# A packed output projection, a causal mask on GpSimd, and earlier first loads

**Profile.** How to read it: one execution, slowest core, us unless ns; L and a number is a source line. 1 busy time by engine, 2 the same in 40 slices (tenths; PEclk the granted TensorE clock), 3 DMA queues, 4 the chain that set the end, 5 groups by cost and what they waited for, 6 DMA issues and landing times. The chain is left out here.

```text
span 1317.9 us, 29188 instructions
## 1 busy us (share of the span) xinstructions
PE 1184.6 (90%) x9266; PEld 677.4 (51%) x9267; DVE 872.5 (66%) x1493; ACT 718.7 (55%) x1585; POOL 296.7 (23%) x275
## 2 busy tenths in 40 slices
PE   3998987999999999999999999999998429999997
PEld 1655552443544544444534444444442318999997
DVE  7443327778768768768768867867861636666765
ACT  1554550767567567566566566666666514444443
POOL 5433330001202202202202202202202421111111
PEclk9999995999999999999999999999999659999999
DMA  3599951747438437437536635634401646666663
GB/s 128 218 296 261 353 233 53 129 68 125 70 62 142 73 54 123 98 54 120 101 53 109 113 53 105 117 53 96 76 2 57 232 157 229 237 227 230 224 232 112
DMA packets 85381, 180.36 MB, mean 137 GB/s; under 512 B 11534, under 2 KB 52177, under 8 KB 79058
## 3 DMA queue, kind: packets, MB, share of 16 engines
q1 hardware_dynamic: 81874, 171.24, 52.2%
q0 software_dynamic: 3456, 8.46, 1.8%
HBM read 91.36 MB, written 46.35 MB: 104 GB/s over the span
## 5 line engine op out<-in xcount | busy, mean ns | idle before, releaser
L683 DVE TENSOR_REDUCE nm<-psA 128x1 f32<-128x640 f32 (+3 forms) x512 | 510.8, 1017 | 156.5 <-PE psA L987 153.6
L943 ACT ACTIVATE wide<-psS 128x512 f32<-128x512 f32 (+1 forms) x896 | 451.3, 573 | 245.2 <-PE psS L1007 126.4
L1004 PE MATMUL psS<-W 104*128 104x512 bf16 (+3 forms) x1024 | 298.7, 347 | 25.0 <-ACT wide L943 23.8
L1016 PE MATMUL psO<-wide,W 128*32 128x512 f32 (+3 forms) x2048 | 229.3, 532 | 0.0
L1004 PEld LDWEIGHTS psS<-W 104*128 104x128 bf16 x1024 | 92.4, 98 | 241.3 <-ACT wide L943 183.3
L985 PE MATMUL psA<-W 96*128 96x512 bf16 x512 | 201.8, 394 | 12.2 <-PEq L178 7.5
L986 PE MATMUL psA<-W 96*128 96x128 bf16 (+3 forms) x512 | 157.3, 307 | 0.0
L1344 ACT ACTIVATE g<-fH,b1T 128x128 f32<-128x128 f32 x320 | 91.5, 369 | 117.7 <-PE fH L1433 112.3
L1433 PE MATMUL fH<-hh,wide 128*128 128x128 bf16 x1920 | 122.1, 221 | 5.0 <-DVE hh L1370 5.0
L1433 PEld LDWEIGHTS fH<-hh,wide 128*128 128x128 bf16 x1920 | 115.2, 99 | 7.4 <-issue 5.7
L987 PE MATMUL psA<-mask_q,identb 128*128 128x128 bf16 x512 | 115.1, 225 | 0.0
(11 more groups left out here) (167 smaller groups left out, 1384.2 us busy)
## 6 DMA issues: line engine op xcount, KB each, us to landing
wide<-W SPq DMA_DIRECT2D x40, 1024.0 KB
W<-qk_parts SPq DMA_DIRECT2D x192, 128.0 KB, 5.2
qk_parts<-part SPq DMA_DIRECT2D x16, 1152.0 KB, 5.4
v_quads<-vs SPq DMA_DIRECT2D x8, 2048.0 KB, 7.6
W<-v_quads SPq DMA_DIRECT2D x32, 512.0 KB, 6.9
W<-qk_parts SPq DMA_DIRECT2D x192, 64.0 KB, 4.6
stage<-in_L_ffn_w_dram SPq DMA_DIRECT2D x16, 512.0 KB, 7.6
wide<-in_L_ffn_w_dram SPq DMA_DIRECT2D x4, 2048.0 KB, 7.8
```

The costliest lines, as they stand in the source:

```text
L683: dve.tensor_reduce(nm[q % 2][:, i, h:h + 1], ps[:, 0:TM + (i + 1) * P], AX.X, ALU.max, negate=True).then_inc(row_read, 1)
L943: act.activation(pr[g % 2][:, h, 512 * k:512 * k + width(bank)], psS[cols_r.bank(kind, "exp", q, u, k)][:, 0:width(bank)], ACT.Exp).then_i ...
L1004: ins = pe.matmul(ps[:, at:at + nq], ks[q][0:SROWS + MROWS, h, kb * P:(kb + 1) * P], qs[q][0:SROWS + MROWS, h, q0:T], start=True, stop=not ...
L1016: ins = pe.matmul(psO[32 * h:32 * h + 32, q0:T], vq[q][:, kb, h, :], pr[g % 2][:, h, at:at + T - q0], start=kb == 0, stop=kb == KB - 1)
```

**Old kernel.**

- median of three runs: 1319.89 us (1318.75 to 1320.24)
- profiled execution, its time and its span: 1319.6 us, 1317.9 us
- busy share: TensorE, VectorE, ScalarE, GpSimd: 90%, 66%, 55%, 23%
- TensorE's granted clock, mean: 0.956

**Task.**

```python
# B=8, T=512, D=256, 16 heads of 16; keys = 512 of ctx, then 512 of x
xn = layernorm(x)
q, kv = xn @ Wq, concat(ctx, xn) @ Wkv
dots = q k^T * 16**-0.5;  dots[key j > query i + 512] = -inf
x = x + tanh(g_xattn) * (softmax(dots) v @ Wout + bout)
h = layernorm(x)
e, score = argmax, max of softmax((h @ w_red) @ normalised(wg)^T)   # 8 experts
x = x + tanh(g_ffn) * score * (gelu(h @ w1[e] + b1[e]) @ w2[e] + b2[e])  # 256 -> 1024 -> 256
```

**Modification.** The sums of the exponentials now fill all 16 spare columns of v for every quad. Each quad's output is copied to one of two buffers `raw`, from which SyncE's transfers pack 16 partitions per head into `pk`, two blocks of 128 partitions in all, and store the sums to DRAM; there they are loaded as a 128x64 tile, inverted by one VectorE instruction, stored again and broadcast into `hT`. GpSimd multiplies and the output projection contracts two blocks of 128 instead of four partly empty ones. The bias is added to the residual rows by GpSimd. The places of the tail move 8 to 15 steps later. The key-side mask matmuls go; GpSimd instead zeroes the exponentials on the wrong side of the diagonal, and the values matmuls of those blocks wait for it. In setup, the first two batches' rows and the projection weights are loaded, and one `vs` buffer is filled; the copies of the selection rows into `ks` move from ahead of the first moments to after the first two batches.

```diff
@@ project
+        def first_loads(sp):
+            load(sp, 0, 0)
+            sp.dma_start(wq_s[:], ...)
+            sp.dma_start(wkv_s[:], ...)
+            load(sp, 1, 1)
+        def fill(pool, p):
+            pool.memset(vs[p][:], 1.0).then_inc(ones_set, 1)
+        before(first_loads, lambda pool: fill(pool, 0))     # runs setup
...
-                select(0)
-                select(1)
                 moments(0, 0)
                 normalise(0, 0)
-                select(2)
-                select(3)
                 batches(dve, body)
@@ project, VectorE's body, at its end
+                    if isinstance(i, int) and i == 0:
+                        select(2 * p)
+                        select(2 * p + 1)
@@ attend
-        TAIL_ROW = {(1, 2): 0, (1, 4): 1, (1, 6): 2, (1, 8): 3, (2, 13): 7, (3, 5): 8}
-        TAIL_COL = {(2, 6): 4, (2, 8): 5, (2, 10): 6}
+        TAIL_ROW = {(1, 10): 0, (1, 12): 1, (1, 14): 2, (2, 0): 3, (3, 4): 7, (3, 12): 8}
+        TAIL_COL = {(2, 12): 4, (2, 14): 5, (3, 1): 6}
@@ attend, SyncE
+                def repack(n, q):
+                    sp.wait_ge(o_out, n + 1)
+                    for h in range(HQ):
+                        o, r = 64 * (q % 2) + DH * h, raw[q % 2]
+                        sp.dma_start(pk[q // 2][o:o + DH, :], r[32 * h:32 * h + DH, :]).then_inc(pk_in[q % 2], 16)
+                        sp.dma_start(sums_d[HQ * q + h:HQ * q + h + 1, :], r[32 * h + DH:32 * h + DH + 1, :]).then_inc(pk_in[q % 2], 16)
+                def collect(tb):
+                    for p in range(2):
+                        sp.wait_ge(pk_in[p], 2 * PK * (tb + 1))
+                    sp.dma_start(lc[:], sums_d.rearrange("h (c n) -> (h c) n", c=CH)).then_inc(l_in, 16)
+                def spread(tb):
+                    sp.wait_ge(l_inv, tb + 1)
+                    sp.dma_start(inv_d.rearrange("h (c n) -> (h c) n", c=CH), li[:]).then_inc(l_st, 16)
+                    sp.wait_ge(l_st, 16 * (tb + 1))
+                    for k in range(KC):
+                        for h in range(P // DH):
+                            o = P // DH * k + h
+                            sp.dma_start(hT[DH * h:DH * (h + 1), k, :], inv_d[o:o + 1, :].to_broadcast([DH, T])).then_inc(r_in, 16)
...
                             load_v(sp, ar, v_d, bn, qn)
+                        if q == 1 and not first:
+                            sp.wait_ge(ot_done, KC * b)
+                        if not (first and q == 0):
+                            repack(n - 1, (q - 1) % QUADS)
+                        if q == 0 and not first:
+                            collect(b - 1)
...
                             send_shift((q + 1) % QUADS, cols_r.count(b, kind, "shift", q))
+                        if q == 0 and not first:
+                            spread(b - 1)
...
                 sp.wait_ge(row_out, 16 * NB * (B - 1))
+                repack(B * QUADS - 1, QUADS - 1)
+                collect(B - 1)
+                spread(B - 1)
                 for w in range(4):
...
                     load_w1(sp, c, w1, w, w1_in)
@@ attend, GpSimd
                 def divide(tb):
-                    for q in range(QUADS):
-                        pool.wait_ge(r_out, QUADS * tb + q + 1)
-                        pool.tensor_tensor(ot[q][:], raw[q][:], hT[:, q % 2, :], ALU.mult).then_inc(ot_done, 1)
+                    pool.wait_ge(x_in, 16 * (tb + 1))
+                    pool.tensor_tensor(xres[:], xres[:], c["boutb"][:].unsqueeze(1).to_broadcast([P, NB, D]), ALU.add).then_inc(xb_done, 1)
+                    pool.wait_ge(r_in, 16 * (P // DH) * KC * (tb + 1))
+                    for k in range(KC):
+                        pool.tensor_tensor(ot[k][:], pk[k][:], hT[:, k, :], ALU.mult).then_inc(ot_done, 1)
+                def clear(b, kind, q, g):
+                    for k, at in enumerate((0, 512) if g == 2 else (0, 2 * P)):
+                        diagonal = pr[g % 2][:, :, at:at + P]
+                        pool.wait_ge(col_read, cols_r.count(b, kind, "exp", q, 4 * g + 3, k if g == 2 else 0))
+                        pool.sem_inc(passed_pool, 1)
+                        pool.affine_select(out=diagonal, in_=diagonal, compare_op=ALU.is_ge, fill=0.0, base=0,
+                                           pattern=[[0, HQ], [1, P]], channel_multiplier=-1).then_inc(cleared, 1)
@@ attend, VectorE: four reciprocals of 128x128 and four shuffles per batch become
+                def inverse_sums(tb):
+                    dve.wait_ge(l_in, 16 * (tb + 1))
+                    dve.reciprocal(li[:], lc[:]).then_inc(l_inv, 1)
@@ attend, TensorE
-                                        qs[q][0:SROWS + MROWS, h, q0:T], start=True, stop=not causal)
-                        if causal:
-                            ins = pe.matmul(ps[:, at:at + P], c["identb"][:], c["mask_k"][:], start=False, stop=True)
+                                        qs[q][0:SROWS + MROWS, h, q0:T], start=True, stop=True)
...
                     pe.wait_ge(col_read, exped)
+                    if g >= 2:
+                        pe.wait_ge(cleared, 4 * n + 2 * (g - 2) + parts[-1] + 1)
...
-                    for q in range(QUADS):
-                        ins = pe.matmul(ps[:, 0:D], ot[q][:, n * P:(n + 1) * P], c["wout"][:, q, :], start=q == 0, stop=q == QUADS - 1)
+                    for k in range(KC):
+                        ins = pe.matmul(ps[:, 0:D], ot[k][:, n * P:(n + 1) * P], c["wout"][:, k, :], start=k == 0, stop=k == KC - 1)
```

More of the change, by code:

```diff
@@ L20 @@
 HQ = HEADS // QUADS
-SN = DH // QUADS
+CH = 8
+PK = 16 * 2 * HQ
 NB = T // P
@@ L126, in load_v, with project @@
                  v_d[bass.ds(b, 1), :, q * 1024:(q + 1) * 1024].rearrange("a p n -> p (a n)")).then_inc(ar.v_in[q], 16)
-def project(nc, c, ar, x, ctx, wq, wkv, parts_d, v_d):
+def project(nc, c, ar, x, ctx, wq, wkv, parts_d, v_d, before):
     with ExitStack() as s:
@@ L176, in batches, with load @@
                 body(B // 2 - 1, p, p == 1)
+        def load(sp, b, p):
+            sp.dma_start(xc[p][:, 0:NB, :], ctx[bass.ds(b, 1)].rearrange("a (n p) d -> p (a n) d", p=P)).then_inc(x_in[p], 16)
+            sp.dma_start(xc[p][:, NB:KB, :], x[bass.ds(b, 1)].rearrange("a (n p) d -> p (a n) d", p=P)).then_inc(x_in[p], 16)
+        def first_loads(sp):
+            load(sp, 0, 0)
+            sp.dma_start(wq_s[:], wq.rearrange("(c p) n -> p c n", p=P)).then_inc(w_in, 16)
+            sp.dma_start(wkv_s[:], wkv.rearrange("(c p) n -> p c n", p=P)).then_inc(w_in, 16)
+            load(sp, 1, 1)
+        def fill(pool, p):
+            pool.memset(vs[p][:], 1.0).then_inc(ones_set, 1)
+        before(first_loads, lambda pool: fill(pool, 0))
         with nc.Block() as block:
@@ L180, in _ @@
             def _(sp):
[L181 to L188, removed]
                 def store(b):
@@ L202, in _ @@
                         sp.wait_ge(tr_done, 4 * b + 4)
-                        load(b + 2, b % 2)
+                        load(sp, b + 2, b % 2)
                     store(b)
@@ L226, in rstd @@
                     pool.tensor_tensor(rs[:], ve[:], c["mhalf"][:, 0:NB], ALU.pow).then_inc(rstd_done, 1)
-                for p in range(2):
-                    pool.memset(vs[p][:], 0.0).then_inc(ones_set, 1)
-                    pool.wait_ge(ones_set, (1 + QUADS) * p + 1)
-                    for q in range(QUADS):
[L232 to L235, removed]
+                rstd(0)
+                fill(pool, 1)
                 def body(i, p, last):
@@ L333, in body @@
                     if isinstance(i, int) and i == 0:
-                        act.wait_ge(ones_set, (1 + QUADS) * (p + 1))
+                        act.wait_ge(ones_set, p + 1)
                     wait(act, v_st[p], 16 * i)
@@ L413, in low_w1, with attend @@
     return eng.tensor_tensor(lo, t, hi, ALU.subtract)
-def attend(nc, c, ar, x, w1, b1, w2, parts_d, v_d, rows_d):
+def attend(nc, c, ar, x, w1, b1, w2, parts_d, v_d, sums_d, inv_d, rows_d):
     N_M = 2
@@ L436, in attend @@
         mT = [sb(f"mT{p}", [MROWS, T], BF16) for p in range(2)]
-        osb = sb("osb", [P, T], F32)
-        lsum = sb("lsum", [P, T], F32)
-        ot = [sb(f"ot{q}", [P, T], F32) for q in range(QUADS)]
+        raw = [sb(f"raw{p}", [P, T], F32) for p in range(2)]
+        pk = [sb(f"pk{k}", [P, T], F32) for k in range(KC)]
+        ot = [sb(f"ot{k}", [P, T], F32) for k in range(KC)]
+        lc = sb("lc", [P, T // CH], F32)
+        li = sb("li", [P, T // CH], F32)
         xres = sb("xres", [P, NB, D], F32)
@@ L470, in attend @@
         skip = sb("skip", [1, E], F32)
-        ge, gs = (a[0:1, 0:TILES * E].rearrange("p (t e) -> p t e", e=E) for a in (lsum, osb))
-        b1n = osb[0:E * FC, 0:P]
+        ge, gs = (a[0:1, 0:TILES * E].rearrange("p (t e) -> p t e", e=E) for a in raw)
+        b1n = raw[1][0:E * FC, 0:P]
         te = sb("te", [1, TILES], F32)
@@ L488, in attend @@
         col_done, col_read = sem("col_done"), sem("col_read")
-        pv_done = sem("pv_done")
```

(112 more changed lines are left out.)

10 lines of the change are left out of this document (2 added, 8 removed).

**Predicted.** The prediction took attention to be bound by TensorE's instruction stream, with ScalarE and VectorE waiting for it. From 1319.9 us it took 46 for attention and 5 for the start and added 20 at the end: 1289 us, range 1266 to 1310.

**Outcome.** New time over old: 0.9639, so faster.

The kernel after takes 1272.05 us as the median (1270.99 to 1272.85), against 1319.87 before: a ratio of 0.9639, with a 95% interval of 0.9622 to 0.9655. The profiled execution spans 1271.1 us, 46.8 less than the 1317.9 before.

A forecast was written before the change was run, and what follows sets the result against it.

The forecast's parts named there:

- Mask matmuls: Attention on TensorE: 512 key-side matmuls removed, counted at 55 ns each by spacing, not the listed 220 ns: 28 us gained.
- Projection: Attention on TensorE: four blocks fall to two, half of 64.8 us; seven of eight batches, some overlap: 23 us gained.
- VectorE's relief: Attention: VectorE loses its reciprocals and shuffles; mentioned without a size of its own.
- The 5 us that the forecast took off the sum of TensorE's two terms: Attention: 46 us taken of 51, since ScalarE would end some of the waits instead.
- GpSimd's clears: Added in attention: should finish before the values matmuls get to them; no size given.
- The late transfers: Attention: SyncE or clears late, TensorE waits some 8 us per batch, 56 over seven, about 1345 us; slower 0.11.
- The start: Before attention: 7.91 us of selection copies move, loads come earlier, a memset lengthens setup: 5 us gained.
- The end: Ahead of the W1 loads: 24 issues of 0.48 us and three landings at an estimated 3 us: about 20 us lost.

**Why the prediction was right, and what it missed.**

The forecast was faster, 1289 us, with 1266 to 1310 as the range; 1272.05 was measured.

**The main cause.** Attention became 64.0 us shorter because three kinds of work left the pace-setting engines: the key-side mask matmuls and half of the projection's matmuls left TensorE, and the reciprocals and shuffles left VectorE. Put back into the kernel after one at a time, they cost 25.3, 21.3 and 13.4 us, and all three at once 62.1 us: 1334.15. Their sum, 60.0, shows that they did not hide one another, and with all three back attention took 816.5 us, as long as before (816.05). The start gave 5.4 us more, and the end took 22.6 back.

**Mask matmuls, right.** The forecast took 55 ns for each of 512 matmuls, their spacing, and not the 220 ns that the profile lists as their duration: 28 us. Measured were 25.3 us, 49 ns each; by the listed duration it would have been 113. The Trainium skill, page TensorE: Matmul & The Clock Gate, section Back-to-back issue gap, gives an isolated spacing of N / 2.4 + 2.5 ns, by which 128 columns would take an estimated 56 ns, and about 81 ns in a stream that loads weights for each matmul. The measured 49 ns, which are net of what the clears had cost, and the 0.05 us from the start of one to the next matmul's in the trace of the kernel before (528.58 to 528.63), are near the first and far from the second.

**Projection, right.** 23 us were forecast for half of its matmuls in seven batches, and 21.3 were measured when the kernel after issued each of them twice.

**VectorE's relief, the term that was mis-sized.** The forecast named the lost reciprocals and shuffles and gave them no price, so that this term stood at nothing. The eight instructions per batch put back cost 13.4 us, so this step was wrong by up to 13 us. The thought behind it, that TensorE alone sets the pace, was too simple: TensorE waits for VectorE to free one of two score banks, and with a reciprocal of 0.94 us between two maxima the weight loads of the row scores waited 24.8 us in all, not 9.2. It is partial, though: about 2 of 6.6 us per batch were on the path. Since the eight stood one to three steps earlier in that run than in the kernel before, 13.4 is a price at those steps. The 5 us that the forecast took off the sum of TensorE's two terms, because ScalarE would end some waits, came out by their size: 46 us were left, and 25.3 and 21.3 make 46.6. That it was ScalarE which ended the waits is not shown.

**GpSimd's clears, right.** The forecast had them finish before the values matmuls get to them. The 128 clears take 0.64 us each, and these matmuls wait 1.6 us for them in the whole kernel, 1.55 of it at the very end of attention, where nothing hides it.

**The late transfers, feared and not seen.** The strongest way to a slower kernel was that SyncE's many transfers come late and TensorE waits 8 us per batch. From 260 to 940 us, within attention, TensorE never waits for the normalised outputs, and once for the shifted rows (engine, tile and line, waited for; us in total, times, longest):

```profile
PEld psS L1025 <- DMA W<-mT: 0.6, 1, 0.6
```

The later places of the tail left room for this. In one batch of the kernel after, GpSimd's multiplications and the projection's first matmuls stand so:

```profile
612.59 2.50 POOL L665 TENSOR_TENSOR ot<-pk,hT 128x512 f32<-128x512 f32 x2 [4.92 <-DMA hT<-inv_sums]
...
618.89 1.08 PE L1047 MATMUL psA<-wout,ot 128*128 128x256 f32 x4
```

The outputs are ready at 615.09, 3.8 us ahead of their use. At the old place, eight steps earlier (21.7 us are 16 steps), TensorE would have come some 7 us too early: an estimate from these rows, as no run has the kernel after with the old places. By themselves the new places are no gain: the kernel before with them alone took 1357.31 us, 37.9 more, because GpSimd there waits 7.3 us for the scattered rows before it can add the sums that VectorE stops for.

**The start, right in sum.** 5 us were forecast and 5.35 measured in the two traces. Which of its parts (earlier loads, the moved selection copies, the longer setup) gave how much was not tried, and other runs with the same start come to attention up to 1.7 us later.

**The end, right in sum, not in its parts.** 20 us were forecast to be lost there, and 22.6 were. The kernel after without the last batch's round trip through DRAM took 1256.09 us, so the round trip costs 16.0. Its three landings took 1.4 to 1.8 us from the start of an issue (957.66 to 959.06, 959.06 to 960.83, 961.41 to 962.88) instead of the estimated 3. What made up for it had not been foreseen: the W1 loads also wait 5.6 us, by the timeline, for the scatter of the batch before, which now comes right behind the last exponentials.

So the range held, and of the 17 us by which the time lies below the forecast VectorE's unpriced relief is the largest part.

**What to carry to other kernels.**

Price a removed matmul by the distance to its successor's start, and the removed instructions of the engine that frees its banks not at zero: with two banks the second-busiest engine was partly on the path here. A round trip through DRAM that hides in the steady loop is paid in full where nothing runs beside it, and all the more when it stands in a queue ahead of loads on which the next stage depends. Before calling a reordering a gain, look at what every in-order queue finds in front of its next wait.

**What the runs showed of the hardware.**

**VectorE stops for GpSimd's memset.** In setup a scaling of 8x16 took 3.10 us in the kernel after and 0.22 before. Its timeline after:

```profile
6.41 3.50 POOL L190 MEMSET vs<- 128x4096 f32 x1
...
6.84 3.10 DVE L1240 TENSOR_SCALAR wgn<-wg_s,wn 8x16 f32<-8x16 f32 x1
...
10.00 0.46 DVE L1245 TENSOR_SCALAR wout<-wout,tg 128x512 f32<-128x512 f32 x1
```

It ends at 9.94, just as the memset does at 9.91. The Trainium skill, page SBUF — State Buffer, section Who interferes with whom, says that VectorE in a two-port mode, which a `tensor_scalar` can enter, and GpSimd exclude each other from a shared pair of ports, and that whoever issues first holds it for its whole instruction; the trace agrees. The maxima, which read PSUM, are as long after as before (1020 and 1017 ns) although GpSimd's clears run beside them.

**The clock falls for a moment in some batches.** In the batch shown of the kernel before, TensorE's granted clock is 0.94 in the interval of 27.9 us and 1.00 in those of 26.3; three of seven batches before and one after have the longer one, 1.6 us each time. By an estimate from these, two more falls at 1.6 us each, some 3 of attention's 64.0 us are the clock's. In the run with the mask put back one fall can be seen closely: eight matmuls of 16x8, spread over 1.05 us at 483.56, and then 0.67 of the full 2.4 GHz from 484 to 486 and 0.50, that is 1.2 GHz, from 486 to 488 us. In the kernel before it falls elsewhere: it is 0.50 from 476 to 478 us, 15 us ahead of that batch's matmuls of 16x8 (491.42) and behind two waits of TensorE for ScalarE, of 1.33 us until 472.68 and of 1.01 until 474.62. The other batches have the same instructions without a fall; what brings it on is not shown.
